# A masked-attention layer over 8192 nodes: VectorE ends a tile behind the next tile's words instead of ahead of them, ScalarE takes the exponential ahead of two small copies

### Which function is being tuned?

```python
# x: 8192 x 128, adj: 8192 x 8192 of 0.0 and 1.0, H, C = 4, 32
q = (x @ Wq + bq).reshape(n, H, C)
k = (x @ Wk + bk).reshape(n, H, C)
v = (x @ Wv + bv).reshape(n, H, C)
attn = einsum('nhc,mhc->hnm', q, k) / sqrt(C)
mask = adj == 0.0
e = where(mask, 0.0, exp(attn - rowmax(attn where not mask)))
alpha = e / where(denom == 0.0, 1.0, denom)
out = einsum('hnm,mhc->hnc', alpha, v)            # then to (n, C * H)
x_r = x @ Ws + bs
beta = sigmoid(concatenate([out, x_r, out - x_r]) @ Wb)
result = layernorm(x + beta * x_r + (1.0 - beta) * out)
```

### What does the change do?

In a unit VectorE runs `attend` of the tile before directly ahead of `weigh_chunk`, behind `take_words` and `shift_piece`; it ran ahead of both. ScalarE runs `exp_chunk` ahead of `copy_xs` of the next tile and of `copy_sums` of the piece before; it ran behind both.

```diff
@@ scalar, loop over UNITS
                 if scan:
                     mask_part(t + 1, 0)
                     mask_part(t + 1, 1)
+                begun, ended = PIECE_AT.get(k), PIECE_AT.get(k - 1)
+                exp_chunk(k)
                 if c == 0 and p + 1 < T:
                     copy_xs(p + 1)
-                begun, ended = PIECE_AT.get(k), PIECE_AT.get(k - 1)
                 if ended and ended[1] is not None:
                     copy_sums(k - 1)
-                exp_chunk(k)
                 if k and UNITS[k - 1][1] == 0 and UNITS[k - 1][0] > 1:
                     normalize(UNITS[k - 1][0] - 1)
@@ vector, loop over UNITS
                 if ended and ended[1] is None:
                     mark_piece(k - 1)
-                if c == 0 and p > 1:
-                    attend(p - 1)
                 if k in SCAN_AT:
                     take_words(SCAN_AT[k])
                 if begun and begun[1] is not None:
                     shift_piece(k)
+                if c == 0 and p > 1:
+                    attend(p - 1)
                 weigh_chunk(k)
```

### What did one profiled run look like?

The page is one execution under the profiler, slowest core; times in us unless marked ns, Lnnn a source line. Parts: engine busy times, 40 slices in busy tenths (PEclk is TensorE's granted clock), DMA queues, the critical chain, the costliest instruction groups (busy, mean ns, idle before and its releaser), DMA issues.

```text
span 2168.6 us, 19995 instructions
## 1 busy us (share of the span) xinstructions
PE 1150.7 (53%) x4708; PEld 694.6 (32%) x4708; DVE 1314.8 (61%) x3330; ACT 836.2 (39%) x1581; POOL 1204.3 (56%) x1745
## 2 busy tenths in 40 slices
PE   6315445477466754557566445764475564342444
PEld 5103223344234432234234222432242332132233
DVE  5768666587557775456656543755484756754355
ACT  2324232244435352334635343543474554330112
POOL 4535626666466646664664566456536454656362
PEclk9557656676658666667767667766687677565565
DMA  9729636566557656565676646674676565213130
GB/s 348 294 96 297 235 129 224 188 226 240 219 188 270 237 215 209 204 209 217 239 260 239 231 161 230 235 281 159 235 273 233 199 252 205 84 59 98 53 88 29
DMA packets 129220, 438.45 MB, mean 202 GB/s; under 512 B 25319, under 2 KB 60606, under 8 KB 96334
## 3 DMA queue, kind: packets, MB, share of 16 engines
q1 hardware_dynamic: 74718, 297.15, 37.0%
q0 software_dynamic: 53808, 135.83, 20.1%
q10 hardware_dynamic: 576, 4.19, 0.5%
HBM read 417.69 MB, written 19.44 MB: 202 GB/s over the span
## 4 chain that ended last, share of the span: by engine, by line
DVE 26%; issue 23%; PE 20%; another core or an unknown queue 10%; DVEq 9%; ACT 9%; ACTq 1%; POOL 0%; DMA 0%; POOLq 0%
PE s_acc L911 5%; PE s_ps_w L764 5%; ACT s_mask L935 4%; DVE s_raw L1126 4%; DVE s_kv L1124 4%; DVE s_kv L1146 3%; ACT s_diag L952 3%; PE s_ps_key L809 3%; DVE s_wtop L1164 2%; DVEq L1163 2%; PE s_ps_key L827 2%; DVE s_top L1208 2%; DVEq L1313 1%; DVE s_d_max L1324 1%
## 5 line engine op out<-in xcount | busy, mean ns | idle before, releaser
L734 POOL DMA_INDIRECT s_kv<-kv_rows,s_rec_in x1057 | 1053.9, 997 | 705.4 <-issue 333.9
L935 ACT ACTIVATE s_mask<-s_adj_in 128x2048 bf16<-128x2048 f32 x252 | 478.3, 1900 | 95.8 <-remote 41.1
L764 PE MATMUL s_ps_w<-s_mask,s_bit_w 128*128 128x512 bf16 x1008 | 367.1, 514 | 270.5 <-ACT s_mask L935 200.9
L911 PE MATMUL s_acc<-s_kv,ident 128*128 128x128 f32 x2114 | 332.5, 322 | 225.5 <-issue 145.6
L911 PEld LDWEIGHTS s_acc<-s_kv,ident 128*128 128x128 f32 x2114 | 317.2, 236 | 246.3 <-issue 151.3
L764 PEld LDWEIGHTS s_ps_w<-s_mask,s_bit_w 128*128 128x128 bf16 x1008 | 112.7, 121 | 495.3 <-ACT s_mask L935 254.8
L959 ACT COPY s_xs<-s_ps_x 128x128 f32<-128x128 f32 x63 | 16.5, 261 | 418.3 <-remote 209.4
L827 PE MATMUL s_ps_key<-s_d_v,s_d_wT 128*128 128x32 f32 x512 | 91.8, 316 | 151.8 <-issue 150.3
L715 POOL DMA_INDIRECT out_rows<-s_yout,s_rec_in x63 | 65.3, 1036 | 175.3 <-ACT s_yout L988 161.6
L1124 DVE TENSOR_TENSOR s_kv<-s_kv,s_ps_q 128x1792 f32<-128x1792 f32 (+17 forms) x76 | 152.7, 2009 | 12.0 <-DMA s_kv<-kv_rows,s_rec_in 10.1
L1126 DVE TENSOR_REDUCE s_raw<-s_kv 128x56 f32<-128x1792 f32 (+17 forms) x76 | 152.6, 2007 | 11.1 <-issue 6.0
(11 more groups left out here) (258 smaller groups left out, 1539.7 us busy)
## 6 DMA issues: line engine op xcount, KB each, us to landing
s_adj_in<-in_adj SPq DMA_DIRECT2D x248, 1024.0 KB
s_kv<-kv_rows,s_rec_in POOLq DMA_INDIRECT x1057
kv_rows<-s_kv SPq DMA_DIRECT2D x16, 512.0 KB, 7.6
s_rec_in<-node_records SPq DMA_DIRECT2D x62, 106.0 KB
s_kv<-in_x_cols SPq DMA_DIRECT2D x4, 1024.0 KB, 8.3
s_adj_in<-in_adj ACTq DMA_DIRECT2D x4, 1024.0 KB
s_d_in<-in_x_cols SPq DMA_DIRECT2D x8, 512.0 KB
s_d_v<-kv_rows SPq DMA_DIRECT2D x8, 512.0 KB
```

The lines of the kernel that those rows point to most:

```text
L734: nc.gpsimd.indirect_dma_start(out=kv[0:n, START[k] + s], out_offset=None, in_=kv_dram[:, :], in_offset=bass.IndirectOffsetOnAxis(ap=rec_i ...
L764: last = nc.tensor.matmul(w[:], bit_w[:, slab], mask[:, k % 2, s * WORD:(s + 1) * WORD], start=False, stop=(slab == SLABS - 1))
L911: last = nc.tensor.matmul(acc[:, c * D:(c + 1) * D], ident[:], kv[:, START[k] + s, D:2 * D], start=(s == 0), stop=(s == SIZES[k] - 1))
L935: nc.scalar.activation(mask[:, q % 2], adj_in[:, q % ADJ_RING], ACT.Sign, accum_out=edges[:, t, h:h + 1]).then_inc(masked, 1)
```

### How long did it take before?

| | |
|---|---|
| time, median of 3 runs | 2162.64 us (2162.57 to 2170.17) |
| the profiled execution: time, span | 2170.41 us, 2168.6 us |
| granted TensorE clock, mean | 0.681 |
| TensorE matmul busy | 1150.7 us (53%) |
| VectorE busy | 1314.8 us (61%) |
| ScalarE busy | 836.2 us (39%) |
| GpSimd busy | 1204.3 us (56%) |
| chain that ended last | VectorE 26%, issue 23%, TensorE 20%, another core or an unknown queue 10%, VectorE's sequencer 9%, ScalarE 9% |

### What did the forecast say?

No single engine is full; the longest chain of hand-overs among VectorE, ScalarE and TensorE sets a unit's length. 2162.6 us, less 20 gained, plus 37 lost, gives about 2180 us, range 2125 to 2225 us.

### Faster or slower?

The edit cost 1.1% of the run time.

The change makes the kernel slower: 2191.14 us (median of 10 runs, 2183.88 to 2197.59) against 2167.88 us before (10 runs, 2161.57 to 2177.28), a ratio of 1.0107 with a 95% interval of 1.0084 to 1.0129. That is about 23 us. Measured once more, in a later session in which the kernel before took 2189.73 us, the same kernel came to 1.0057 (1.0030 to 1.0085), about 12 us. Both intervals lie above 1, so the change costs time; how much is known less well, between 0.3% and 1.3%.

What follows compares the result with a forecast made beforehand.

Steps and rivals of the forecast that it cites:

- main reason for the loss: VectorE in head-piece units: without `attend` filling the wait for scores, the maximum waits 1.3 us and weighing starts some 1.4 us later.
- The size of the loss: The 32 head pieces: a chain about 1.8 us longer each, 45 to 58 us in all, counted as 37 us.
- discount for slack: Head pieces: slack should hide some of the 45 to 58 us loss, leaving 37 us.
- The wait for `z`: ScalarE: gate exponential waits for `z` until about 1194.0; piece's exponential starts near 1194.9, not 1193.14; chain about 1.8 us longer.
- The gain from the words: VectorE: 3.98 us of words fit into each of 13 waits at `attend`; at most 52 us, about 20 us expected.
- The early exponential: ScalarE's earlier exponential brings little by itself, since VectorE waited for it once, for 2.3 us.

### Why was the prediction right?

The forecast was slower, 2180 us, 17 us above before: a gain of 20 us and a loss of 37 us. Measured were 23 us in one session and 12 us in another. Its main reason for the loss held. The gain did not exist, and one part of the loss had no price that could be measured; that the sum came out so near is in part luck.

**The main cause.** In a unit that works on a head piece of the dense tile, VectorE must wait for TensorE's scores before it takes the row maximum. `attend`, 1.8 us of VectorE's work for the tile before, used to run while TensorE made the scores. The change puts `attend` behind the maximum, so VectorE idles first and does `attend` afterwards, with the weighing of the values behind both. From the end of the maximum to the start of the weighing, taken from the starts and ends of the instructions in the traces, it was 0.15 us in the median and 4.7 us in sum over the 32 pieces before, and 2.08 us and 58.8 us after. With `attend` put between the words (`take_words`, VectorE's search for the largest adjacency words of a row, 4 us in a unit) and the maximum, and the rest as in the change, that stretch is 4.7 us again and the ratio to the kernel before was 0.9967 (0.9945 to 0.9988); the whole change, on another chip, had 1.0057 (1.0030 to 1.0085). With ScalarE's gate exponential put behind the piece's exponential in both, the ratios were 0.9950 (0.9930 to 0.9969) and 1.0052 (1.0026 to 1.0079). Pairs from one chip, which differ in the gate exponential's place too, are 15.1 us (2197.50 to 2182.38) and 23.8 us apart (2200.20 to 2176.39). So this order costs about 20 us of 2188 us.

**The size of the loss.** The prediction took the weighing to be 1.4 us later for each of 32 pieces, 45 us, and, with ScalarE's delay and some slack, counted 37 us in the end. VectorE's stretch grew by 54 us (58.8 less 4.7), 1.7 us for each piece, and about 20 us of them reached the end. So the discount for slack was too small; what took up the other 34 us was not tried.

**The wait for `z`.** The prediction reasoned that ScalarE's gate exponential waits for `z`, which `attend` gives, and stands ahead of the exponential of the head piece, and that the piece's chain is therefore 1.8 us longer. The delay is there: 68.3 us after against 8.5 us before from maximum to exponential, 1.9 us for each piece. But with the gate exponential moved behind the piece's exponential, the delay gone and all else as in the change, the ratio was 1.0052 (1.0026 to 1.0079), against 1.0057 with the delay. These two ran on different chips, so a price of a few us is not excluded, but nothing like the 1.8 us for each of 32 pieces, 58 us, is left. That step failed as a main cause. What hid the delay was not tried.

**The gain from the words.** The prediction expected about 20 us from words that run inside the wait of `attend`, whose largest part was 156.8 us. This step failed. That wait did fall, to 68.2 us, but the maximum's wait rose from 101.0 to 224.4 us: VectorE met the delay one group of instructions later. Two kernels on one chip that differ only in whether the words stand ahead of `attend` or behind it (both with `attend` ahead of the maximum and with the early exponential) took the same time, ratios 0.9967 (0.9945 to 0.9988) and 0.9969 (0.9937 to 1.0000). No gain was measured, and one of 20 us, 0.9%, is excluded. This error and the one in the loss are of nearly the same size and went opposite ways, which is why the sum, 17 us, came out near the 12 to 23 us measured.

**The early exponential.** The prediction said that it brings little by itself. ScalarE's half of the change alone gave 0.9969 (0.9937 to 1.0000), a gain of some 7 us with an interval that ends at none; beside the late `attend` no gain was seen (1.0057 with it on one chip, 1.0060 without it on another).

**What stays open.** Why the whole change cost 1.07% in the first session and 0.57% in the later one is not explained; the intervals just touch (1.0084 and 1.0085). The kernel before itself took 2167.88 us in the first session, and 2187.52 and 2189.73 us on the two chips of the experiments; the cause of that is not known either.

### What carries over to other kernels?

A block of work that has its inputs early belongs in front of the wait whose end others need next, and never between that wait and what they need. When a wait on a late engine is filled by moving work, look for the next wait on the same engine further down the queue: if it grows by what the first one lost (here 114 us off one, 123 us on the other), only the place of the wait has changed. And a delay that shows in the trace of every unit, such as 1.9 us on 32 exponentials, still has no price until it is taken away alone and the time falls.

The Trainium skill, "PSUM — Partial Sum Buffer", section "Engine vs sequencer instructions", calls the queues of ScalarE and VectorE strict FIFO. This case's trace agrees: ScalarE stood 3.42 us at the gate exponential, until 1188.41, though the piece's exponential behind it had had its shifted maximum since 1186.76, for the last 1.65 us of that wait.

### What did the runs show of the hardware?

VectorE's waits of 10 us and more at `attend` and at the row maximum move to whichever of the two stands first: before, 7 of them stood at `attend`'s wait for the sums and 4 at the maximum; after, 3 and 5, and the longest at the maximum rose from 18.9 to 34.2 us. That speaks for a late TensorE and not for a delay of VectorE's own, though no run here took TensorE's lateness away. Single executions of one kernel also spread about as much as the effect in question: the whole change ran from 2183.88 to 2197.59 us in ten timed runs and took 2175.98 us with the profile, so medians of many runs decide here, and traces only say where to look.
